# Attention and routing: a new order of GpSimd's work, shifted units, padding rows written late, and a mask penalty in eight quarter-size matmuls

## The diff under test

Units start three pairs in, and the last are of two and three pairs: (0,3), (3,4), (7,4) ... (23,4), (27,2), (29,3). Each unit has its own table of steps. On GpSimd the power of the second layer norm goes one step later and ahead of the head blocks, scatters go later, and the last part of every engine's queue is written out by hand. The table is no longer filled: each expert's section is longer by 128 rows, and 128 empty rows are written behind each expert's last row, at an address read from the totals. The penalty of the mask goes into PSUM with eight matmuls of 64 x 64 where there were four of 64 x 128. Some of the tail's PSUM tiles move from bank 6 to banks 3 and 7.

```diff
+TE = T + P
-UNITS = [(GP * g, GP) for g in range(NG - 1)] + [(NP - 4, 3), (NP - 1, 1)]
+UNITS = [(0, 3)] + [(GP * g + 3, GP) for g in range(NG - 2)] + [(NP - 5, 2), (NP - 3, 3)]
+def unit_steps(u):
+    first, n = UNITS[u]
+    last = first + n - 1
+    at = dict(xb=last, onT=last + 2, o0=last + 3, o1=last + 4, scale=last + 5, pick=last + 6, ranks=last + 9)
...
+    if u == NU - 4:
+        at.update(pick=last + 5, ranks=last + 6)
+    if u == NU - 3:
+        at.update(o1=last + 3, scale=last + 4, pick=last + 4, ranks=last + 5)
+    return at
...
         @block.sync
             for g in range(4, NG):
-                for j in range(4):
-                    fill(4 * (g - 4) + j)
                 load_x(g)
...
+            sp.wait_ge(s_end, 1)
+            for e in range(E // 2, E):
+                end = sp.value_load(ends[0:1, e:e + 1], min_val=0, max_val=TE * e + T)
+                sp.dma_start(rows[bass.ds(end, P), :], empty[:]).then_inc(p_out[e], 16)
             for u in range(NU - UR, NU):
                 sp.wait_ge(r_out[u % UR], rows_out(u))
...
                 if s < E:
+                    sp.wait_ge(p_out[s], 16)
...
         @block.gpsimd
             def scatter(u, k):
-                pool.wait_ge(s_fill[p % 4], 16 * (p // 4 + 1))
...
-            for i in range(FIRST, LAST):
+            for i in range(FIRST, NP - 3):
...
+                if (u := unit_at(i - 1, "scale")) is not None:
+                    rstd2(u)
+                    token_ids(u)
                 if 0 <= i + 2 < NP:
+                    head_blocks(i + 2)
+                if (u := unit_at(i, "xb")) is not None:
+                    base_rows(u)
+                for u, (first, n) in enumerate(UNITS[:NU - 5]):
+                    k = i - (first + n - 1 + 11)
+                    if 0 <= k < n:
+                        send(u, [k])
+            head_blocks(NP - 1)
+            base_rows(NU - 1)
+            send(NU - 5, [0, 1, 2, 3])
+            send(NU - 4, [0])
+            rstd2(NU - 3)
+            token_ids(NU - 3)
+            send(NU - 4, [1, 2, 3])
+            send(NU - 3, [0])
+            rstd2(NU - 2)
+            token_ids(NU - 2)
+            send(NU - 3, [1, 2, 3])
+            send(NU - 2, [0])
+            rstd2(NU - 1, 1, 2)
+            rstd2(NU - 1, 0, 1)
+            token_ids(NU - 1)
+            send(NU - 2, [1])
+            send(NU - 1, [0, 1, 2])
...
         @block.scalar
+            act.wait_ge(s_end, 1)
+            for e in range(E // 2):
+                end = act.value_load(ends[0:1, e:e + 1], min_val=0, max_val=TE * e + T)
+                act.dma_start(rows[bass.ds(end, P), :], empty[:]).then_inc(p_out[e], 16)
...
         @block.vector
             dve.wait_ge(s_tot, 1)
+            v.tensor_copy(ends[:], ps[0:1, 7, 0:E]).then_inc(s_end, 1)
...
         @block.tensor
-                    for j in (0, 2, 1, 3):
+                    for j, b in ((0, 0), (2, 1), (0, 1), (2, 0), (1, 0), (3, 1), (1, 1), (3, 0)):
                         m = j // 2
-                        mm(psS[:, j, :], eye2[64 * m:64 * m + 64].rearrange("p a b -> p (a b)"),
+                        mm(psS[64 * b:64 * b + 64, j, :], eye2[64 * m:64 * m + 64, b, :],
                            pen[64 * m:64 * m + 64].rearrange("p a b -> p (a b)"), start=True, stop=False, skip_group_check=True)
...
+            attend(NP - 2)
+            transpose_p(NP - 1)
+            transpose_o(NU - 1, "onT", part(NU - 1, 0))
+            attend(NP - 1)
+            project_o(NU - 1, 0)
+            transpose_o(NU - 1, "onT1", part(NU - 1, 1))
+            rank(NU - 2)
+            project_o(NU - 1, 1)
+            spin(12)
+            rank(NU - 1)
```

More of the change, by code:

```diff
@@ L47, in group_ops, with unit_at @@
             if step == early.get((name, g), GP * g - lead)]
-def unit_at(step, lag):
-    return next((u for u, (first, n) in enumerate(UNITS) if first + n - 1 + lag == step), None)
+def unit_steps(u):
+    first, n = UNITS[u]
+    last = first + n - 1
+    at = dict(xb=last, onT=last + 2, o0=last + 3, o1=last + 4, scale=last + 5, pick=last + 6, ranks=last + 9)
+    if u == 0:
+        at.update(xb=last + 3, onT=last + 3, o0=last + 4)
+    if u == NU - 4:
[3 more added lines that the diff above has]
+    return at
+def unit_at(step, name):
+    return next((u for u in range(NU) if unit_steps(u)[name] == step), None)
 def unit_of(p):
     return next(u for u, (first, n) in enumerate(UNITS) if first <= p < first + n)
-def ranked_at(step):
-    return next((u for u, (first, n) in enumerate(UNITS) if first + n - 1 + (9 if u < NU - 3 else 7) == step), None)
 def part(u, m):
     n = UNITS[u][1]
-    return range(0, min(n, 2) if n == GP else n) if m == 0 else range(2, n if n == GP else 2)
+    half = 2 if n == GP or u == NU - 1 else n
+    return range(0, half) if m == 0 else range(half, n)
 def group_at(step, lead):
@@ L233, in build @@
         o_out = [sem(f"result_out{u}") for u in range(R)]
+        p_out = [sem(f"padding_out{e}") for e in range(E)]
         b_tx, b_xg, b_up = sem("b_transposed"), sem("b_xT"), sem("b_up")
@@ L243, in last_o, with await_filled, await_read, groups_of @@
         def last_o(u):
-            return nth("o1" if len(part(u, 1)) else "o0", u)
+            return "o1" if len(part(u, 1)) else "o0"
+        def await_filled(eng, name, u):
+            eng.wait_ge(filled[bank_of(name, u)], nth(name, u))
+        def await_read(eng, name, u):
+            eng.wait_ge(freed[bank_of(name, u)], nth(name, u))
+        def groups_of(u):
+            first, n = UNITS[u]
+            return range(first // GP, (first + n - 1) // GP + 1)
+        def o_ps(u, m):
+            return ps[:, bank_of(f"o{m}", u), 0:3 * OW].rearrange("p (k c) -> p k c", c=OW)
+        def r_ps(u):
+            return ps[:, bank_of("r", u), 0:E * UNITS[u][1]]
         def rows_out(u):
@@ L379, in scatter @@
                                      oob_is_err=False).then_inc(r_out[r], 16)
[L381 to L388, removed]
-                if 0 <= i + 2 < NP:
[L390 to L422, removed]
@@ new lines, in base_rows @@
+            def base_rows(u):
+                first, n = UNITS[u]
+                for gr in groups_of(u):
+                    pool.wait_ge(x_in[gr], 16)
+                wait(pool, freed[6], nth("weights", 2) if u == 0 else 0)
+                if u >= 2:
+                    await_read(pool, last_o(u - 2), u - 2)
+                g.tensor_tensor(out=xb[:, u % 2, 0:n, E:OW], in0=X[:, first:first + n, :],
+                                in1=bo_e[:, None, E:OW].to_broadcast([P, n, D]), op=ALU.add).then_inc(s_xb, 1)
@@ new lines, in rstd2, with token_ids @@
+            def rstd2(u, lo=0, hi=2):
+                n = UNITS[u][1]
+                pool.wait_ge(s_ve2, 2 * u + 2)
+                g.tensor_tensor(out=row[:, u % UR, 0:n, OW + 3 + lo:OW + 3 + hi], in0=ve2[:, u % 2, 0:n, lo:hi],
+                                in1=half[:, None, lo:hi].to_broadcast([P, n, hi - lo]), op=ALU.pow).then_inc(s_rs2, 1)
+            def token_ids(u):
+                first, n = UNITS[u]
+                g.iota(row[:, u % UR, 0:n, OW + 1:OW + 2].bitcast(I32), pattern=[[P, n], [0, 1]], base=P * first,
+                       channel_multiplier=1).then_inc(s_tok, 1)
@@ new lines, in send, with head_blocks @@
+            def send(u, ks):
+                if ks[0] == 0:
+                    pool.wait_ge(s_nm2, u + 1)
+                    pool.wait_ge(s_tok, u + 1)
+                    pool.wait_ge(s_gate, u + 1)
+                    pool.wait_ge(s_pos, u + 1)
+                for k in ks:
+                    scatter(u, k)
+            def head_blocks(p):
+                pool.wait_ge(freed[7], nth("k", p // GP))
+                wait(pool, s_cdve, 3 if p == 0 else 0)
+                wait(pool, s_s, p - 2)
+                c = P * (p % GP)
+                g.tensor_tensor(out=Kb[:, p % 3, :, :],
+                                in0=KT[:, p // GP % 2, c:c + P][:, None, :].to_broadcast([P, 4, P]),
+                                in1=hmask[:, :, None].to_broadcast([P, 4, P]), op=ALU.mult).then_inc(s_kb, 1)
@@ new lines, in _ @@
+            for i in range(FIRST, NP - 3):
+                for gr in range(NG):
+                    if i == GP * gr - (8 if gr < 2 else 6):
+                        pool.wait_ge(s_ve1, gr + 1)
+                        wait(pool, s_xn, GP * (gr - 1))
+                        g.tensor_tensor(out=rs1[:, gr % 2, :], in0=ve1[:, gr % 2, :], in1=half[:, 0:1].to_broadcast([P, GP]),
+                                        op=ALU.pow).then_inc(s_rs1, 1)
+                        if gr == 0:
+                            more_consts()
+                if (u := unit_at(i - 1, "scale")) is not None:
+                    rstd2(u)
+                    token_ids(u)
+                if 0 <= i + 2 < NP:
+                    head_blocks(i + 2)
[5 more added lines that the diff above has]
+                        send(u, [k])
```

(190 more changed lines are left out.)

242 lines of the change are left out of this document (92 added, 150 removed).

## The program it belongs to

```python
# x: (64, 64, 128), ctx: (64, 64, 128), mask: (1, 1, 64, 64)
q, k, v = heads(layernorm(x) @ Wq.T + bq), heads(ctx @ Wk.T + bk), heads(ctx @ Wv.T + bv)
scores = einsum('bhqd,bhkd->bhqk', q, k) / sqrt(8)
scores = where(mask == 0, -1e9, scores)
x = x + merge(softmax(scores) @ v) @ Wo.T + bo

z = layernorm(x)                             # what the experts are given
t = layernorm(z) * ln_g + ln_b               # the expert layer has a norm of its own
probs = softmax(z @ Wr + br)                 # 8 experts
gate, e = max(probs), argmax(probs)
x = x + gate * (relu(t @ W1[e] + b1[e]) @ W2[e] + b2[e])
```

## The kernel as it stood

| | |
|---|---|
| median of three runs | 296.07 us (288.49 to 297.29) |
| profiled execution | 293.15 us, span 291.4 us |
| TensorE matmul busy | 249.6 us, 86% |
| VectorE busy | 227.2 us, 78% |
| ScalarE busy | 171.4 us, 59% |
| GpSimd busy | 139.9 us, 48% |
| DMA, mean | 125 GB/s; 22.09 MB written to HBM, 14.11 MB read |

### One profiled run, no edit

One profiled execution on the slowest core, in us unless ns is written; L12 is line 12 of the kernel. 1 busy time (PEld: TensorE's weight loads), 2 busy tenths in 40 slices (PEclk: granted clock), 3 DMA queues, 4 the chain that ended last, 5 costly groups with the idle time before them and its releaser, 6 DMA issues.

```text
span 291.4 us, 8975 instructions
## 1 busy us (share of the span) xinstructions
PE 249.6 (86%) x3178; PEld 194.5 (67%) x3178; DVE 227.2 (78%) x682; ACT 171.4 (59%) x336; POOL 139.9 (48%) x161
## 2 busy tenths in 40 slices
PE   8589999999899889889788996129999999999970
PEld 2247777766667656666556775104699999999970
DVE  7637869998989999987969794334678999999960
ACT  2449786785775847757626542000357888888830
POOL 2932340731923935927805707475035545455551
PEclk9959999999999999999979799558999999999997
DMA  6999999999999998000000000011412222222100
GB/s 209 319 219 279 222 238 264 212 268 262 270 278 283 274 274 188 20 12 12 30 2 9 30 3 29 12 46 46 85 45 54 68 66 77 68 67 67 45 32 0
DMA packets 49611, 36.32 MB, mean 125 GB/s; under 512 B 3087, under 2 KB 45460, under 8 KB 49568
## 3 DMA queue, kind: packets, MB, share of 16 engines
q1 hardware_dynamic: 46864, 31.11, 46.8%
q0 software_dynamic: 2272, 4.27, 4.6%
q10 hardware_dynamic: 432, 0.38, 0.5%
HBM read 14.11 MB, written 22.09 MB: 124 GB/s over the span
## 4 chain that ended last, share of the span: by engine, by line
PE 69%; DVE 16%; issue 8%; POOL 4%; POOLq 1%; ACT 1%; DVEq 0%; ACTq 0%
PE ps L918 12%; PE ps L929 11%; PE ps L821 8%; PE ps L832 8%; PE ps L808 6%; PE ps L781 4%; PE ps L857 4%; PE ps L804 3%; PE ps L899 3%; DVE mx L582 3%; PE ps L786 3%; DVE Pr L599 3%; PE ps L884 2%; POOL rows_dram L377 2%; PE ps L911 1%
## 5 line engine op out<-in xcount | busy, mean ns | idle before, releaser
L428 POOL DMA_INDIRECT out<-ot,G x39 | 37.8, 970 | 44.8 <-DVE ot L770 29.8
L456 ACT ACTIVATE PT<-ps 128x512 f32<-128x512 f32 x64 | 34.9, 595 | 36.3 <-PE ps L832 36.2
L582 DVE TENSOR_REDUCE mx<-ps 128x16 f32<-128x1024 f32 x32 | 39.1, 1222 | 19.1 <-PE ps L808 19.1
L409 POOL TENSOR_TENSOR row<-ve,half 128x8 f32<-128x8 f32 (+2 forms) x9 | 13.8, 1528 | 65.0 <-DVE ve L701 65.0
L470 ACT ACTIVATE Pr<-Pr,rowany 128x1024 f32<-128x1024 f32 x32 | 36.7, 1148 | 10.8 <-DVE Pr L599 10.6
L821 PEld LDWEIGHTS ps<-VB,PT 128*64 128x64 f32 x1024 | 33.4, 137 | 14.4 <-issue 14.3
L395 POOL TENSOR_TENSOR Kb<-KT,hmask 128x512 f32<-128x512 f32 x32 | 33.3, 1046 | 13.5 <-PE ps L808 8.7
L599 DVE TENSOR_TENSOR Pr<-ps,mx 128x1024 f32<-128x1024 f32 x32 | 38.9, 1216 | 0.1
L821 PE MATMUL ps<-VB,PT 128*64 128x18 f32 x1024 | 36.8, 212 | 2.2 <-issue 0.8
L377 POOL DMA_INDIRECT rows_dram<-row,posi x32 | 32.5, 1016 | 8.4 <-issue 8.0
L832 PE MATMUL ps<-ident,Pr 128*128 128x128 f32 x256 | 35.9, 284 | 0.7 <-issue 0.7
(11 more groups left out here) (131 smaller groups left out, 437.6 us busy)
## 6 DMA issues: line engine op xcount, KB each, us to landing
rows_dram<-empty SPq DMA_DIRECT2D x32, 528.0 KB
WA<-in_wpk SPq DMA_DIRECT2D x8, 578.0 KB
G<-rows_dram SPq DMA_DIRECT2D x39, 66.0 KB
X<-in_x SPq DMA_DIRECT2D x8, 256.0 KB, 7.7
C<-in_ctxT SPq DMA_DIRECT2D x8, 256.0 KB, 6.9
XT<-in_xT SPq DMA_DIRECT2D x8, 256.0 KB, 6.6
out<-ot,G POOLq DMA_INDIRECT x39
rows_dram<-row,posi POOLq DMA_INDIRECT x32
```

What stands on the lines that cost most here:

```text
L428: g.indirect_dma_start(out=out, out_offset=bass.IndirectOffsetOnAxis(ap=G[:, q, D + 1:D + 2].bitcast(I32), axis=0), in_=ot[:, q, :], in_of ...
L456: a.activation(PT[:, p % 2, 512 * m:512 * m + 512], ps[:, 4 + m, :], ACT.Copy).then_inc(freed[4 + m], 1)
L582: v.tensor_reduce(out=mx[:, i % 2, :], in_=psS.rearrange("p g (i k) -> p g i k", k=S), axis=AX.X, op=ALU.max).then_inc(s_mx, 1)
```

## Timing with the edit

New time over old: 0.9643, so faster.

The changed kernel takes 279.61 us (median of four runs, 278.43 to 280.23), the kernel before, with one more run on the same chip, 293.59 us. The ratio is 0.9643, with a 95% interval of 0.9548 to 0.9739. The profiled execution took 279.16 us.

The account below looks back on a forecast made before the run. TensorE's pace was taken to bound the attention stage, with later losses through VectorE and GpSimd, and queued scatters the tail. From 296 us, minus 7 (attention) and 11 (tail), expert stage unchanged, it predicted 278 us, range 269 to 287.

Parts of the forecast that it names:

- 11 us in the tail: Between last attention product and gathers: scatters starting earlier cut 27 us to about 16, a gain of 11 us.
- The hold on VectorE: Later attention stage: a tiny VectorE operation of 1.72 us was read as held up by a GpSimd pass.
- about half of the 13 us back: Attention stage: 13 us lost against TensorE's pace (177.02 us, not 164); moving GpSimd's powers one step later regains 7 us.
- the 164 us that TensorE's pace alone gave: Attention stage: 32 pairs at 4.5 us from 16 us, plus some 4 us lag, put the last product near 164 us.
- "I count nothing" for the removed fills: First 110 us: the removed block fills free DMA time where TensorE set the pace anyway; no gain counted.
- its 27 us: Old kernel, last attention product (177.02) to gathers (204.16): blamed on the last unit's power behind scatters of about 1.28 us.
- The padding writes: Tail: eight writes over two queues, about 0.5 us per issue, run beside the scatters and end perhaps 2 to 4 us later.
- The quarter-size penalty matmuls: Attention stage: eight replace four that took 0.40 us; counted as nothing, within 0.1 us either way per pair.
- The strongest way to a slower kernel: Reordered waits stall TensorE's queue in each unit and padding writes serialise before the gathers, eating both gains: near 303 us.

## Looking back

### Why the prediction was right, and where a step failed

The prediction was 278 us, from 296: 7 us in the attention stage and 11 us in the tail. The kernel took 279.61 us, from 293.59 by the larger set of runs: 14.0 us and not 18. That the time still came within 1.6 us is in part luck: the forecast started from 296, 2.5 us above the larger set. The traces divide it into 4.0 us in the attention stage, 9.4 us in the tail and 0.6 us in the expert stage.

**The main cause is the order of GpSimd's queue.** Its last scatter of a token row ended at 188.59 us instead of 202.69 us, 14.1 us earlier, and the expert stage's gathers, which wait for it, started 13.45 us earlier. In all eight traces, of both kernels and their variants, the gathers follow that end by 1.46 to 2.12 us. Moving nothing but GpSimd's powers, in the kernel before, took the time to 285.74 us (0.9754 of the time before); putting them back, in the changed kernel, left 0.9918, instead of 0.9643. In the changed kernel one power moved ahead of five scatters brought the last scatter and the gathers 4.8 us forward, and the kernel took 274.81 us. The rest of the change was not separated: no kernel had the shifted units or the new tail alone.

**The hold on VectorE was read rightly.** The reading was that a tiny VectorE operation of 1.72 us was being held by a GpSimd pass, because GpSimd waited in order and then did its passes in a bunch. Shown: with only the powers moved to later places, six groups of two-input operations fell from 20.7 to 11.2 us, the last attention product came 6.0 us earlier, and the kernel took 285.74 us. The row maxima and subtractions, whose scores come from PSUM, took 1.2 us each in every pair, before and after. The forecast put the hold down to the second norm's powers; the runs moved the first norm's with them, so the shares are not shown, though in the kernel before GpSimd waited 52.7 us for the second norm's variances and 6.9 us for the first's. The Trainium skill, page "SBUF — State Buffer", section "Who interferes with whom", says that a VectorE instruction with two SBUF inputs contends with a GpSimd instruction that reads SBUF, through ports that one of them locks, and that the order of issue decides which one blocks. The trace agrees that it is held: the operation of 1.80 us began at 94.98 us, in the middle of a GpSimd pass that ran until 95.74. But the end of that pass was not enough here: the operation ended at 96.78 us, with the next pass, which had begun at 95.72 and ended at 96.75 us.

**The step that failed: "about half of the 13 us back".** By pair 27 the changed kernel led by 11.2 us, nearly all of the 13. It then gave back 5.3 us in one step, because the second norm's power for pairs 23 to 26 stood behind five scatters (about 6.4 us of queue), and TensorE idled 5.2 us. After that idle time its granted clock was 0.50 (1.2 GHz, the lower of its two levels) from 166.4 to 180 us, and a product took 1.90 us instead of 1.11. From the last row maximum to the last product it was 8.46 us; with the power moved ahead of the scatters, at the full clock, it was 6.00 us. With the power first, the last product started at 165.03 us, close to the 164 us that TensorE's pace alone gave. So 4.0 us is a gain of 11 less a loss of 7, not a half that never came, and that it lies near the forecast's 7 is luck.

**"I count nothing" for the removed fills was wrong.** Before, TensorE paused 2.3 us within the attention stage for nothing that the profile shows; in the changed kernel it does not. With 17 MB of fills put back into a spare table there are 2.8 us of such pauses, one with 1.83 us followed by half the clock, and the kernel takes 285.41 us. All five traces with fills have such pauses, 1.3 to 6.1 us, and none of the three without. That the fills bring the pauses is shown by this; the size, 1.5 to 5.8 us in time, is not settled. What TensorE waits for stays open. The Trainium skill, page "Runtime: NRT & Kernel Launch", section "Instruction fetch mechanics", says that each engine fetches its instructions by DMA while it runs, and that this is mostly hidden; the DMA queues of kind instruction moved 0.44 and 0.14 MB here, but no row shows a late fetch.

**In the tail, the size was nearly right, the reason partly, and its terms were off against each other.** 11 us were expected from scatters that start earlier, 9.4 came. The forecast let the last 17 scatters start 13.5 us ahead of the last attention product, take 26 us with the powers between them, and end 12 us behind it. They started 17.8 us ahead, took 33.4 us and ended 15.6 us behind it. GpSimd stood still in this stretch for 8.0 us (3.46, 2.65 and 1.88 us), waiting for ranks and gates, which the forecast put at nothing; the earlier start, which came of a late product, and padding writes that cost little made up for most of it, by luck.

The forecast also said that the kernel before lost its 27 us because the last unit's power stood behind scatters. Moving that power alone ahead of them gave nothing (ratio 1.002), though the totals came 4.5 us earlier behind the last product. The number of scatters left counts for more: 13 behind the last attention product before, 7 after, 6 × 1.28 = 7.7 us of the 10.1 us by which GpSimd is done sooner behind that product (202.69 − 177.02 = 25.7 us, and 188.59 − 172.99 = 15.6 us). Leaving four out of the kernel before shortened its tail by 4.2 us. The count is not all: ahead of the last three scatters of the changed kernel GpSimd waited 1.88 us for VectorE's last steps on their ranks, which TensorE worked out behind 12 filler matmuls (their result is not used) of 4.77 us at half the clock. What the fillers cost is not shown, as no kernel was run without them.

**The padding writes** were to end 2 to 4 us behind the scatters. They cost 0.65 us at most: the gathers follow the last scatter by 2.12 us, for 1.47 us before.

**The quarter-size penalty matmuls** were counted as nothing within 0.1 us a pair: 0.34 us of the chain for 0.33. No kernel was run for this alone.

The strongest way to a slower kernel, TensorE's queue stalled by reordered waits and padding writes that serialise, came in a small part: the one stall of 5.2 us.

### What to carry to other kernels

Find the in-order queue whose last item starts the next stage, and count what is left in it when the stage's main engine is done: here 13 scatters at 1.28 us against 7 explained most of the tail, and moving a single item within the old kernel's queue changed the middle of the tail but not its end. Then look at what the last items themselves wait for, here ranks that stood behind another engine's filler. Place small operations behind inputs that are already there, since an engine that waits in order works off its backlog later in a bunch, and the bunch holds up whoever shares its path. A gain on the way is not kept by itself: compare the two traces pair by pair, not only at the ends.

### What was unexpected of the hardware

- A VectorE operation of 0.15 us was held for 3.08 us, to the end of two GpSimd passes in a row, though it was recorded as begun 0.78 us ahead of the first; a bunch of passes can cost it more than one pass.
- TensorE paused up to 1.83 us in the middle of a product without a shown cause, only in traces in which the 17 MB of fills ran. That pause was followed by a granted clock of 0.50 (1.2 GHz) for the next 4.7 us; pauses of 0.57 and 0.78 us in the kernel before were followed by 1.00.
- Eight matmuls on quarter tiles took 0.41 us where four on half tiles took 0.40 us: halving the tile's columns and doubling the count changed nothing here.
